# A long convolution on one core: ScalarE issues the stores of y and the second half's kernel stores and copy

**Profile.** The page is one execution under the profiler, slowest core; times in us unless marked ns, Lnnn a source line. Parts: engine busy times, 40 slices in busy tenths (PEclk is TensorE's granted clock), DMA queues, the critical chain, the costliest instruction groups (busy, mean ns, idle before and its releaser), DMA issues.

```text
span 116.2 us, 2925 instructions
## 1 busy us (share of the span) xinstructions
PE 111.8 (96%) x1166; PEld 92.3 (79%) x1166; DVE 85.7 (74%) x214; ACT 41.9 (36%) x78; POOL 22.9 (20%) x59
## 2 busy tenths in 40 slices
PE   4999999999999999999999999999999999999991
PEld 4987788888888878788788888787888888888870
DVE  0057757798988879999989998040389989898852
ACT  5126622730860527993017990007201010101100
POOL 4113100060488888100003300003000000000000
DMA  2899999200000000000006089999263999999954
GB/s 68 190 289 260 347 420 429 96 6 3 0 0 0 3 0 0 3 6 0 0 11 226 6 242 287 299 291 285 57 226 101 254 301 363 374 390 369 396 202 167
DMA packets 10846, 20.23 MB, mean 174 GB/s; under 512 B 2192, under 2 KB 3248, under 8 KB 10416
## 3 DMA queue, kind: packets, MB, share of 16 engines
q1 hardware_dynamic: 10832, 20.04, 53.5%
HBM read 15.76 MB, written 5.59 MB: 184 GB/s over the span
## 4 chain that ended last, share of the span: by engine, by line
PE 95%; DVE 1%; POOL 1%; issue 0%; POOLq 0%
PE cv L820 11%; PE bank L770 10%; PE bank L773 9%; PE bank L772 9%; PE cv L822 6%; PE cv L864 4%; PE bank L756 4%; PE bank L784 3%; PE ps_h L728 3%; PE ps_h L734 3%; PE cv L712 3%; PE bank L786 3%; PE bank L785 3%; PE ps_h L731 3%; PE bank L760 3%; PE bank L763 3%
## 5 line engine op out<-in xcount | busy, mean ns | idle before, releaser
L770 PE MATMUL bank<-x_hi,w_hi 128*128 128x512 f32 x48 | 19.1, 399 | 0.0
L773 PE MATMUL bank<-x_lo,w_hi 128*128 128x512 f32 x48 | 18.7, 390 | 0.0
L772 PE MATMUL bank<-x_hi,w_lo 128*128 128x512 f32 x48 | 18.7, 390 | 0.0
L820 PE MATMUL cv<-x,g 128*64 128x256 f32 x120 | 18.1, 380 | 0.0
L372 ACT ACTIVATE x<-bank 128x512 f32<-128x512 f32 x16 | 9.6, 598 | 18.4 <-PE bank L786 17.2
L471 DVE TENSOR_TENSOR x_lo<-x,x_hi 128x512 fp32r<-128x512 f32 x16 | 12.6, 822 | 2.9 <-ACT x_hi L325 2.8
L599 DVE TENSOR_TENSOR cv<-cv,both 128x256 f32<-128x256 f32 x15 | 6.5, 433 | 9.1 <-PE cv L831 9.1
L310 POOL TENSOR_TENSOR x<-x 128x512 f32<-128x512 f32 x4 | 6.4, 1612 | 31.9 <-ACT x L372 31.9
L822 PEld LDWEIGHTS cv<-x,g 128*64 128x64 f32 x120 | 8.6, 137 | 4.4
L604 DVE COPY_PREDICATED x<-mask,cv 128x512 f32<-128x512 int32 (+1 forms) x16 | 11.4, 717 | 0.5
L822 PE MATMUL cv<-x,g 128*64 128x128 f32 x120 | 11.7, 273 | 0.0
(11 more groups left out here) (187 smaller groups left out, 209.4 us busy)
## 6 DMA issues: line engine op xcount, KB each, us to landing
g<-shifts SPq DMA_DIRECT2D x32, 256.0 KB, 5.9
y<-x SPq DMA_DIRECT2D x15, 256.0 KB, 5.5
x<-xt SPq DMA_DIRECT2D x3, 1024.0 KB, 9.1
shifts<-kpad SPq DMA_DIRECT2D x2, 640.0 KB, 4.2
x<-xt SPq DMA_DIRECT2D x4, 256.0 KB, 5.8
w_f<-wt SPq DMA_DIRECT2D x3, 256.0 KB, 5.6
w_f<-wt SPq DMA_DIRECT2D x2, 128.0 KB, 3.3
a_f<-at SPq DMA_DIRECT2D x1, 256.0 KB, 7.4
```

Of the source, the lines that this page charges most:

```text
L770: T.matmul(bank[o][:], w_hi[:, k, P * o:P * (o + 1)], x_hi[:, t % 2, k], start=(k == 0), stop=False)
L772: T.matmul(bank[o][:], w_lo[:, k, P * o:P * (o + 1)], x_hi[:, t % 2, k], start=False, stop=False)
L773: last = T.matmul(bank[o][:], w_hi[:, k, P * o:P * (o + 1)], x_lo[:, t % 2, k], start=False, stop=False)
L820: T.matmul(acc[c0:c0 + HALF, i], g[:, slot, i, c0:c0 + HALF], xh, start=True, stop=False)
```

**Old kernel.**

| what | value |
|---|---|
| median of 3 runs | 119.0 us (118.97 to 119.83) |
| profiled execution: time, span | 118.0 us, 116.2 us |
| TensorE matmul busy | 111.8 us (96% of the span), clock 1.00 |
| VectorE, ScalarE, GpSimd busy | 85.7, 41.9, 22.9 us |
| chain that ended last | PE 95%, DVE 1%, POOL 1% |
| first sixteen Toeplitz loads issued | from 65.30 us, over 10.52 us |
| DMA share and rate, 76 to 78 us and 78 to 80 us | 1.06 and 1.06; 291 and 285 GB/s |
| DMA share and rate, 82 to 84 us | 0.10; 25 GB/s |
| shared product of pair 1 and of two late pairs starts on PE | 82.92; 104.92, 106.92 us |
| issue of one store of y on SP | 0.36 to 0.77 us |

**Computes.**

```python
# L0: routed low-rank layer, added to x (B=64, H=32, L=512)
base   = einsum('btd,od->bto', x, W)
logits = einsum('btd,ed->bte', x, Wr) + 5.0 * one_hot(ids)
gates  = softmax over the two best experts, scattered to E=8
x = x + base + 2.0 * einsum('bter,bte,eor->bto', einsum('btd,erd->bter', x, A), gates, Bm)

# L1: S4D long convolution along L, added to x
dtA = (-exp(log_A_real) + 1j*A_imag) * exp(log_dt)[:, None]
K   = 2.0 * einsum('hn,hnl->hl', Cc*(exp(dtA)-1)/A, exp(dtA[:, :, None]*arange(L))).real
y   = irfft(rfft(x, 2L) * rfft(K, 2L))[..., :L] + x * D[:, None]
x   = x + y * (arange(L) < length[:, None])
```

**Modification.** SP keeps all input loads, the first half's kernel stores and copy, and all Toeplitz loads; the Toeplitz loads of slots 8 and up wait for the second copy (`s_kr2`) and no longer alternate with stores. ScalarE gets the second half's kernel stores, the wait for them and the copy, between `gated_high(3)` and `first_layer(3)`; it then issues the store of pair n-1 behind the shared product of pair n, and the last stores and the final wait.

```diff
-            store_kernels(0)
-            copy_kernels(0)
+            store_kernels()
+            copy_kernels()
             for q in range(SLOTS):
                 load_toeplitz(q)
-            store_kernels(1)
-            copy_kernels(1)
-            for n in range(len(UNITS)):
-                store(n)
-                if n < H // 2 - SLOTS:
-                    load_toeplitz(SLOTS + n)
-            sp.wait_ge(s_y, 16 * len(UNITS))
+            sp.wait_ge(s_kr2, 16)
+            for q in range(SLOTS, H // 2):
+                load_toeplitz(q)
...
+            def second_kernels():
+
+                act.wait_ge(s_kz, 16)
+                act.wait_ge(s_ksb, 2)
+                rows = kpad[BATCH:H]
+                kernels_ = rows[:, P:KROW].rearrange("(j c) (a b) -> c a j b", c=COLS, b=HOP)
+                for c in range(COLS):
+                    act.dma_start(kernels_[c], ksb[STEP * c:STEP * c + NA, 1]).then_inc(s_kw2, 16)
+                act.wait_ge(s_kw2, 16 * COLS)
+                src = bass.AP(tensor=rows.tensor, offset=rows.offset, ap=[[0, SPREAD], [KROW, BATCH], [1, KROW]])
+                act.dma_start(shifts[:, BATCH:H], src).then_inc(s_kr2, 16)
+
+            def store(n):
+
+                h0, nh, _, o0, o1 = UNITS[n]
+                act.wait_ge(s_sel, n + 1)
+                o = x1(h0 // ROWS)[:, h0 % ROWS:h0 % ROWS + nh, o0:o1].rearrange("p h k b -> p h (k b)")
+                c0, c1 = (h0 % 2) * KB * B + o0 * B, ((h0 % 2) + nh - 1) * KB * B + o1 * B
+                act.dma_start(y[h0 // 2][:, c0:c1], o).then_inc(s_y, 16)
...
             rotations(1)
             gated_high(3)
+            second_kernels()
             first_layer(3)
             for n in range(FAST):
                 shared_product(n)
+                if n:
+                    store(n - 1)
+            for n in range(FAST - 1, len(UNITS)):
+                store(n)
+            act.wait_ge(s_y, 16 * len(UNITS))
```

More of the change, by code:

```diff
@@ L139, in build @@
             sem(n) for n in ("s_x01", "s_t12", "s_t32", "s_shared", "s_both", "s_joined"))
+        s_kw2, s_kr2 = sem("s_kw2"), sem("s_kr2")
         s_logit, s_h, s_used, s_lgt, s_gt, s_sum, s_k, s_conv = (
@@ L182, in _, with store_kernels, copy_kernels @@
             sp.wait_ge(s_kz, 16)
-            def store_kernels(n):
-                sp.wait_ge(s_ksb, n + 1)
-                rows = kpad[bass.ds(n * BATCH, BATCH), P:KROW].rearrange("(j c) (a b) -> c a j b", c=COLS, b=HOP)
+            def store_kernels():
+                sp.wait_ge(s_ksb, 1)
+                rows = kpad[0:BATCH, P:KROW].rearrange("(j c) (a b) -> c a j b", c=COLS, b=HOP)
                 for c in range(COLS):
[L189 to L194, removed]
+                    sp.dma_start(rows[c], ksb[STEP * c:STEP * c + NA, 0]).then_inc(s_kw, 16)
+                sp.wait_ge(s_kw, 16 * COLS)
+            def copy_kernels():
+                rows = kpad[0:BATCH]
                 src = bass.AP(tensor=rows.tensor, offset=rows.offset, ap=[[0, SPREAD], [KROW, BATCH], [1, KROW]])
-                sp.dma_start(shifts[:, bass.ds(n * BATCH, BATCH)], src).then_inc(s_kr, 16)
-                sp.wait_ge(s_kr, 16 * (n + 1))
+                sp.dma_start(shifts[:, 0:BATCH], src).then_inc(s_kr, 16)
+                sp.wait_ge(s_kr, 16)
             def load_toeplitz(q):
```

**Effect.** The changed kernel takes 121.28 us (median of 6 runs, 120.05 to 122.93) against 119.1 us for the kernel before (6 runs, 118.37 to 120.54). The profiled execution took 121.18 us; its span is 119.4 us, 3.2 us more than the 116.2 us of before.

The account below looks back on a forecast made before the run. TensorE, busy for 96% of the span, was taken as the bound. Wait until 80 us plus 4.56 us gives 84.6, against 84.92 wanted by pair 2: no stall or a few tenths, so 119.2 us, range 118.3 to 122.0 us.

Parts of the forecast that it names:

- likeliest case: ScalarE's wait for the second kernel stores ends at 80 us, TensorE stalls not at all or a few tenths: 119.2 us.
- the strongest way to the other side: Stores still land only at 83.97 us, pair 2 starts at 88.5 instead of 84.9 us, TensorE loses 3.6 us: 122.6 us.
- bad case: Second kernel stores land only at 83.97 us, so TensorE loses 3.6 us at pair 2: 122.6 us.
- No gain from a freed SP: SP's reloads can start about four microseconds earlier, but nothing on TensorE waits for them: no gain counted.
- no loss from the stores of y: Second stage: an issue takes 0.36 to 0.77 us, and ScalarE has over 1.6 us idle in each pair.
- the same end: Kernel's end as before: the last stores leave once the last masked copies are done, from another engine.
- That the stores, on a queue of their own, need not stand behind the loads: Ahead of the last eviction, ScalarE's wait for its stores ends at 80 us, between bounds of 79.0 and 84.0.
- The budget: After the wait come 4.56 us of work; pair 2 wants it at about 84.92, so 80.3 us is free.
- its 2.59 us: Term of the 4.56 us between wait and pair 2: from the copy's issue until `both` can start, 2.59 us.

**Why the prediction was right in its range and wrong in its likeliest case.**

The time lies inside the stated range of 118.3 to 122.0 us, but 2.1 us above the 119.2 us of the likeliest case. What happened is the mechanism that was told as the strongest way to the other side: that the kernel stores land as late as before, and TensorE has to stop at pair 2. "Within 1%" had been given a chance of 0.62, and "slower by over 1%", which came, 0.33. That the range still held the time was luck in part, because the sum for this bad case, 122.6 us, lies outside it.

**The main cause.** ScalarE now waits for the second half's kernel stores to land before it evicts the last tile, and these land only at 83.83 us, 5.8 us after ScalarE had issued them. Eviction, shared product, VectorE's add and masked copy follow late, and TensorE starts pair 2 at 88.00 us, after 2.3 us of idle time. Three runs show it. With the stores of y alone on ScalarE the kernel took 0.997 of the time before (0.992 to 1.003). With the kernel stores, wait and copy alone there it took 1.018 (1.007 to 1.029). With everything on ScalarE but the wait and the copy moved behind the eviction and the first shared product it took 0.996 (0.991 to 1.000), while the stores landed as late as ever, at 83.73 us.

**No gain from a freed SP, no loss from the stores of y, the same end: right.** SP's reloads did not start about four microseconds earlier, as had been expected with stores that land at 80 us, but 0.6 us earlier (87.86 instead of 88.44 us), because they wait for the copy, which leaves only at 83.83 us. That TensorE never waited for them, before or after, is what mattered. ScalarE's issues of y fitted into its idle time: 0.34 us mostly, and where one took 1.44 us, in the run with only the stores of y on ScalarE, TensorE did not notice. The end is 0.1 us longer. The Trainium skill (DMA: Bandwidth & Descriptors, Issuing engines are not separate DMA queues) says that starting DMAs from several engines only saves issue time on the sequencer. This case agrees: TensorE was busy for 111.8 us before and after, and the saved issue time of SP bought nothing.

**That the stores, on a queue of their own, need not stand behind the loads, so that the wait ends at about 80 us: this step failed.** The wait ended at 83.83 us, as from SP's queue before (83.97 us). The second queue existed (4.88 MB went through it), and yet 8 KB stores from it stood behind 256 KB loads of the other queue that had been issued earlier. Counted from the end of the stores' issue, the wait took 5.76 us with sixteen loads ahead, 5.66 us with sixteen ahead and six more behind, the engines full (share 1.08), 3.59 us with twelve ahead and four behind, and 1.10 us with eight ahead. The order of issue across both queues fits these, and neither taking turns from the start nor starvation does: a store that takes a turn after every small portion of the loads would have passed most of the backlog, and a starved one would have waited for the six as well.

It was the data that was late, and not only the sign of its landing. In the changed kernel no packet of the stores moved from 76.27 to 81.10 us, while SP's queue moved 1.33 MB; then all 320 went from 81.1 to 83.1 us, among 218 packets of the loads, and the wait ended 0.7 us later. With six more loads behind, the stores' packets went from 80.1 to 82.2 us, although the loads kept the engines busy until about 87.6 us. The Trainium skill (DMA: Bandwidth & Descriptors, Queues, rings and completion order) says that each DMA engine takes turns between the queue rows packet by packet, and also that a DMA's semaphore increment lands only after every earlier write of that engine, across its queues. The trace agrees with the first from 81.1 us on, when packets of both queues go side by side, but for 4.8 us before that the issued stores took no turn at all. The second isn't needed for the delay, since the data itself had not moved. Where the issued stores were held until then isn't shown by any run here.

**The budget, that the wait may end at 80.3 us for free: right, and slightly strict.** With twelve loads ahead it ended at 80.97 us and TensorE lost 0.2 us.

**The size of the loss in the bad case, 3.6 us: too large by 1.1 us.** TensorE lost 2.5 us in the profiled execution. From the end of the wait to pair 2 the forecast had 4.56 us; measured were 4.17 us (83.83 to 88.00). The term that was off is the eviction with the way to `both`: its 2.59 us were paced by TensorE's banks, and with all banks long full ScalarE needed 1.93 us (84.41 to 86.34); handing over to VectorE and TensorE took back some of that, which leaves 0.4 us. A further 0.14 us is the wait, which ended at 83.83 and not at 83.97 us. The rest, 0.6 us, is that this execution reached its kernels that much later while the wait ended about when it did before, so that pair 2 was wanted at about 85.5 instead of 84.9 us. That is chance, and no part of the forecast: 83.83 + 4.17 - 85.5 = 2.5 us, close to the measured 2.0% (2.4 us).

**What to carry to other kernels.**

Moving a DMA to another engine moves its waits into that engine's order of work: look for the wait on landing, put it behind whatever the critical engine will need next, and keep only the issue early. Don't count on a second queue to carry a small transfer past large ones that were issued before it; count their bytes that are still to be moved and divide by the rate that the trace shows, whichever queue they are in. Here 1.33 MB at 275 GB/s, 4.8 us, went between the issue of the first store and its first packet. If the small one must be early, hold back some of the large ones: holding back half of sixteen loads cost nothing here (1.0001, 0.996 to 1.004).

**What the runs showed of the hardware that was not expected.**

- Four stores of 8 KB, issued from ScalarE's queue, landed 6.2 to 6.5 us after their issue began, with about 1.4 MB of SP's loads still to be moved at the last of them (280 GB/s over some 5 us), and 1.4 to 1.5 us after it with the engines idle. From SP's own queue they had taken 6.1 to 6.7 us in the kernel before, and 5.1 to 5.7 us in the run with only the stores of y on ScalarE. Their packets did not begin to move until 81.10 us, 4.8 us after the first issue; from then on they went side by side with those of the loads.
- In the run with only the kernel stores, wait and copy on ScalarE, TensorE stood still for 2.97 us ahead of pair 2, and the clock granted to it then fell from 1.00 to 0.62 and 0.52 for about 4 us, half speed being 1.2 of 2.4 GHz. Its windows (the third-last column is the granted clock):

```profile
86.00:88.00 2.00, 0.00 (x0) 0.00 (x0) 0.91 (x2) 1.12 (x4) 1.14 (x1) 1.00 0.00 0
88.00:90.00 2.00, 1.70 (x18) 1.33 (x20) 1.97 (x6) 0.28 (x1) 0.00 (x0) 0.62 0.35 131
90.00:92.00 2.00, 2.00 (x27) 1.63 (x25) 0.63 (x2) 0.00 (x0) 0.00 (x0) 0.52 0.85 184
92.00:94.00 2.00, 2.00 (x47) 1.71 (x45) 1.75 (x4) 0.28 (x1) 0.00 (x0) 1.00 0.91 313
```

  Behind the gap of 2.31 us in the changed kernel's profile it stayed at 1.00. So a gap of this length can cost more than itself. This execution took 123.64 us at a mean granted clock of 0.986. The same mean stands beside one more of the four runs of that version (122.84 us), two of the six of the changed kernel (122.83 and 122.93 us) and one of the ten with twelve loads ahead (122.48 us). The 30 runs with the stores of y alone on ScalarE, with the later wait or with eight loads ahead, whose profiles have no gap at pair 2, were never under 0.996, nor were those of the kernel before beside them. Where in those four runs the clock fell isn't shown, as they have no trace.
